# Loading the weights of a recommendation tower two units at a time, in rows of 8 KB

### Which function is being tuned?

```python
e = jnp.stack([tbl_0[ids[:, 0]], ..., tbl_7[ids[:, 7]]], axis=1)        # 1024 x 8 x 1024
t = jnp.tanh(relu(e[:, not_idx] @ Wn1 + bn1) @ Wn2 + bn2)
iv = e.at[:, not_idx, :].set(t)
def pair_fuse(pairs, W1, b1, W2, b2):
    v = jnp.concatenate([iv[:, pairs[:, 0]], iv[:, pairs[:, 1]]], axis=-1)
    return relu(v @ W1 + b1) @ W2 + b2
and_out = pair_fuse(and_pairs, Wa1, ba1, Wa2, ba2)                      # 2 pairs
or_out = pair_fuse(or_pairs, Wo1, bo1, Wo2, bo2)                        # 1 pair
z = (and_out.sum(1) + or_out.sum(1) + einsum('bfh,f->bh', iv, remaining)) / count
h = maximum(concatenate([z, dense_ctx], 1) @ W_top1 + b_top1, 0)
h = maximum(h @ W_top2 + b_top2, 0)
y = h @ W_top3
```

### What does the change do?

From unit 8 on, one transfer brings units u and u + 1 (u even, up to 66) into two neighbouring slots of the ring; unit 68 is loaded alone. On the host the two units are stored side by side, so that each partition's row is one run of 8 KB in the chip's memory and in the ring. The transfer waits until both slots are free, and the splits of both units wait for the semaphore of the first slot, that is for the whole transfer. Everything else stays.

```diff
--- before.py
+++ after.py
@@ -59,6 +59,9 @@
 STAGE_UNITS = [len(s[2]) for s in STAGES]
 FIRST_UNIT = [sum(STAGE_UNITS[:i]) for i in range(len(STAGES))]
 UNITS = sum(STAGE_UNITS)
+
+
+PAIRED = range(RAW, UNITS - 1, 2)
 
 SUMS = [1 + max(r for u in us for r in u.results[:len(u.slots)]) for _, _, us in STAGES]
 WHOLE = {}
@@ -274,6 +277,12 @@
             def load(u):
                 sp.dma_start(wraw[:, u % RAW, :], units[u, :, :]).then_inc(raw_in[u % RAW], 16)
 
+            def load_pair(u):
+
+                two = units[u:u + 2, :, :].rearrange("u p c -> (u p) c").rearrange("(p j) c -> p (j c)", j=2)
+                dst = wraw[:, u % RAW:u % RAW + 2, :].rearrange("p j c -> p (j c)")
+                sp.dma_start(dst, two).then_inc(raw_in[u % RAW], 16)
+
             sp.dma_start(num_sb[:, :], numbers).then_inc(lists_in, 16)
             load(0)
             sp.dma_start(ident[:, :], ident_in).then_inc(ident_in_sem, 16)
@@ -291,8 +300,12 @@
                 if u == REM_LOAD_AT:
                     sp.dma_start(rem[:, :], or_bias.to_broadcast([P, H])).then_inc(rem_set, 16)
 
-                sp.wait_ge(w_split, u - RAW + 1)
-                load(u)
+                if u in PAIRED:
+                    sp.wait_ge(w_split, u - RAW + 2)
+                    load_pair(u)
+                elif u - 1 not in PAIRED:
+                    sp.wait_ge(w_split, u - RAW + 1)
+                    load(u)
 
             sp.wait_ge(y_stored, 1)
             sp.dma_start(y_dram.rearrange("p o -> o p"), y_row[:, :]).then_inc(y_out, 16)
@@ -473,7 +486,8 @@
         def _(act):
             def split_w(u):
 
-                act.wait_ge(raw_in[u % RAW], 16 * (u // RAW + 1))
+                slot = u % RAW - 1 if u - 1 in PAIRED else u % RAW
+                act.wait_ge(raw_in[slot], 16 * (u // RAW + 1))
                 if u >= SPLIT:
                     act.wait_ge(unit_done, u - SPLIT + 1)
                 act.activation(wsp[:, u % SPLIT, 0, :], wraw[:, u % RAW, :], ACT.Copy).then_inc(w_hi, 1)
@@ -812,6 +826,9 @@
            a["W_top2"].reshape(1, T1 // P, P, T2).transpose(0, 2, 1, 3).reshape(1, P, UCOL)])
 
 
+    first, last = PAIRED[0], PAIRED[-1] + 2
+    units[first:last] = units[first:last].reshape(-1, 2, P, UCOL).transpose(0, 2, 1, 3).reshape(-1, P, UCOL)
+
     vectors = np.concatenate([a["L0_rec_bn2"], a["L0_rec_bo1"], a["W_top3"].reshape(-1)]).reshape(1, BIAS_COLS)
 
     numbers = np.concatenate(
```

### What does the profiler show before the change?

How to read it: one execution, slowest core, us unless ns; L and a number is a source line. 1 busy time by engine, 2 the same in 40 slices (tenths; PEclk the granted TensorE clock), 3 DMA queues, 4 the chain that set the end, 5 groups by cost and what they waited for, 6 DMA issues and landing times.

```text
span 176.9 us, 2691 instructions; the slowest of 8 cores (169.2 to 176.9 us)
## 1 busy us (share of the span) xinstructions
PE 163.0 (92%) x1030; PEld 147.1 (83%) x1030; DVE 114.9 (65%) x147; ACT 104.9 (59%) x138; POOL 28.1 (16%) x26
## 2 busy tenths in 40 slices
PE   6839999999995299999999999999999999999984
PEld 5519999998883288999999888889999988888982
DVE  3125797809904668375655799887686559999730
ACT  2224767329505876957656977773553389777621
POOL 0830028400020200404234250110000000000000
PEclk9996999999999879999999999999999999999999
DMA  4999999899999999864646379999999966898000
GB/s 38 307 255 319 290 320 250 252 312 353 336 275 295 318 295 282 297 217 154 204 138 211 129 215 263 331 323 251 359 349 328 345 217 226 253 274 286 26 0 0
DMA packets 13240, 43.75 MB, mean 247 GB/s; under 512 B 2650, under 2 KB 2779, under 8 KB 13100
## 3 DMA queue, kind: packets, MB, share of 16 engines
q1 hardware_dynamic: 10604, 38.34, 68.2%
q0 software_dynamic: 2624, 5.25, 12.8%
HBM read 47.77 MB, written 0.00 MB: 270 GB/s over the span
## 4 chain that ended last, share of the span: by engine, by line
PE 68%; DMA 20%; DVE 5%; ACT 3%; issue 3%; POOL 0%; DVEq 0%; ACTq 0%; POOLq 0%
DMA wraw<-units 15%; PE acc_ps L456 11%; PE acc_ps L457 11%; PE acc_ps L458 11%; PE acc_ps L386 10%; PE acc_ps L387 10%; PE acc_ps L388 10%; PE fill_ps L359 6%; DMA rows<-tables,lists 3%; DVE wsp L670 3%; ACT wsp L479 1%; DMA num_sb<-numbers 1%; ACT rows L563 1%; PE acc_ps L450 1%; DVE rows L707 0%
## 5 line engine op out<-in xcount | busy, mean ns | idle before, releaser
L670 DVE TENSOR_TENSOR wsp<-wraw,wsp 128x1024 fp32r<-128x1024 f32 x69 | 82.9, 1222 | 41.1 <-ACT wsp L479 40.5
L479 ACT ACTIVATE wsp<-wraw 128x1024 fp32r<-128x1024 f32 x69 | 72.1, 1059 | 46.9 <-DMA wraw<-units 27.4
L386 PE MATMUL acc_ps<-X,wsp 128*128 128x256 f32 x192 | 55.9, 291 | 0.0
L387 PE MATMUL acc_ps<-X,wsp 128*128 128x256 f32 x192 | 54.8, 286 | 0.0
L388 PE MATMUL acc_ps<-X,wsp 128*128 128x256 f32 x192 | 54.8, 285 | 0.0
L456 PE MATMUL acc_ps<-wsp,X 128*128 128x512 f32 (+1 forms) x114 | 44.1, 387 | 0.1
L457 PE MATMUL acc_ps<-wsp,X 128*128 128x512 f32 (+1 forms) x114 | 43.0, 377 | 0.0
L458 PE MATMUL acc_ps<-wsp,X 128*128 128x512 f32 (+1 forms) x114 | 42.8, 376 | 0.0
L386 PEld LDWEIGHTS acc_ps<-X,wsp 128*128 128x128 f32 x192 | 37.3, 194 | 0.6 <-issue 0.5
L387 PEld LDWEIGHTS acc_ps<-X,wsp 128*128 128x128 f32 x192 | 37.4, 195 | 0.1
L388 PEld LDWEIGHTS acc_ps<-X,wsp 128*128 128x128 f32 x192 | 37.3, 194 | 0.0
(11 more groups left out here) (70 smaller groups left out, 60.9 us busy)
## 6 DMA issues: line engine op xcount, KB each, us to landing
wraw<-units SPq DMA_DIRECT2D x69, 512.0 KB, 9.8
bias<-vectors SPq DMA_DIRECT2D x1, 1152.0 KB, 19.2
rem<-and_bias POOLq DMA_DIRECT2D x2, 512.0 KB, 10.0
rem<-or_bias SPq DMA_DIRECT2D x1, 512.0 KB, 23.5
pair<-dense SPq DMA_DIRECT2D x1, 324.0 KB
rows<-tables,lists POOLq DMA_INDIRECT x10, 13.6
rem<-tables,lists POOLq DMA_INDIRECT x8, 4.8
ident<-ident_in SPq DMA_DIRECT2D x1, 72.0 KB, 5.7
```

The costliest lines, as they stand in the source:

```text
L386: pe.matmul(out, w[:, 0, :], x[:, :, 0, :], start=first, stop=False)
L387: pe.matmul(out, w[:, 0, :], x[:, :, 1, :], start=False, stop=False)
L479: act.activation(wsp[:, u % SPLIT, 0, :], wraw[:, u % RAW, :], ACT.Copy).then_inc(w_hi, 1)
L670: dve.tensor_tensor(wsp[:, u % SPLIT, 1, :], wraw[:, u % RAW, :], wsp[:, u % SPLIT, 0, :].bitcast(f32), ALU.subtract).then_inc(w_split, 1)
```

### What were the times without the change?

| | |
|---|---|
| time, median of 3 runs | 180.66 us |
| the profiled execution's own time | 178.72 us |
| its span on the slowest core (5); all cores | 176.9 us; 169.2 to 176.9 us |
| granted TensorE clock, by core | 0.971 to 0.990 |
| TensorE busy | 163.0 us (92%) |
| VectorE / ScalarE / GpSimd busy | 114.9 / 104.9 / 28.1 us |
| DMA moved | 43.75 MB, mean 247 GB/s |
| ScalarE's splits waiting for a unit to land | 27.4 us in 15 waits, longest 7.0 |
| SyncE's loads waiting for VectorE to free a slot | 117.8 us in 60 waits |
| the chain that ended last | PE 68%, DMA 20% (units 15%), DVE 5%, ACT 3% |

### Did it help?

New time over old: 1.0212, so slower.

The changed kernel took 184.96 us (median of 5 runs, 181.97 to 190.8) beside 179.24 us of the kernel before (178.05 to 181.81). In some executions the cores of a die, or of both, show a lower granted clock and the time is some per cent longer; ratios, means and mean spans of several runs are taken without these, medians with them. The changed kernel stands at 1.0212 of before, 95% interval 1.0123 to 1.0301. The profiled execution took 182.46 us, its slowest core 180.7 us. In the profiled executions the mean span of the eight cores is 178.8 us, beside 174.4 us before, so that nearly every core is later, not the slowest alone.

The account below looks back on a forecast made before the run. The weight-unit stream was taken to set the end in few places, TensorE being busy 163.0 of 176.9 us. 180.66 + 1.5 + 0.5 - 0.8 = 181.9 us, lowered to 181.4 for possibly hidden late arrival; range 177.5 to 184.5.

Parts of the forecast that it names:

- Unit 16 waits for unit 17: Between 50 and 62 us: unit 16 counts as landed only with unit 17, making the copies and TensorE 1.5 us later.
- Packets of twice the size move 5% more: Ten paired units needed by 57 us: 8 KB rows go as single packets, estimated 5% gain, 0.8 us back.
- The strongest way to the other side: Full stretches: packets move 15% more, units 3 us earlier by 57 us, time 176.5 us; over 2% faster had chance 0.18.
- In the stages between: Between the early stretch and the end: TensorE doesn't idle, has up to five split units in hand; no loss counted.
- The wait for two free slots: Half a unit less under way, some 0.8 us; matters at the end, where unit 68 lands at 165.58 us; 0.5 us counted.

### Why was the prediction right in its direction and wrong in its place?

The kernel with pairs took 1.0212 of the time before (1.0123 to 1.0301). The main cause is the loading in pairs in the stages where the splits run at about the rate of the loads, the OR layer (from unit 24) and the summed layers (from unit 48): a unit can be split only when its partner has landed too, and a pair is asked for only when two slots are free. With pairs only from unit 24 on the kernel took 1.0193 of before (1.0031 to 1.0355), with pairs only up to unit 23 it took 0.998 (0.9937 to 1.0022). The size of the rows isn't the cause: with two 4 KB-row transfers issued together, and both splits waiting for both, the kernel took 1.044 (1.0211 to 1.0669). Of the two parts of pairing the joint landing was the dearer one there: with a wait of each split for its own unit the mean of three runs was 179.8 us, with the joint wait the mean of two was 185.6 us.

The prediction was 181.4 us, that is 0.7 us more than before or 1.004 of it, with a range of 177.5 to 184.5 and chances of 0.62 for a change within 2% and 0.20 for slower by more. The loss was 1.0212, some 3.8 us, on the 2% line with an interval on both sides of it. Two of the five runs (181.97 and 182.46 us) lie in the range, and the median of all five (184.96 us) just above it. That the runs come near the forecast owes more to the width of the range than to the sum, whose terms went as follows:

- Unit 16 waits for unit 17, which puts the copies behind it, and with them TensorE, 1.5 us later. The wait is there, but the net effect at this place was not a loss: on the slowest core of each kernel the copies began at 57.83 us instead of 60.20, and TensorE was busy for 10.14 us of the stretch from 50 to 62 us instead of 6.57. In the mean of the cores the first tanh input was read at 54.2 us instead of 55.5. Only part of that is the pairs' doing, as two other kernels that loaded these units singly had it at 54.5 and 54.7 us.
- Packets of twice the size move 5% more, 0.8 us back. No measurement stood behind the 5%, and none bears it out: in the windows of 5 us between 20 and 160 us with a DMA share of at least 0.97 (135 and 123 windows of all cores) the engines moved 311 GB/s per full share before and 312 GB/s after. What the units gained early fits another reason: their larger packets took more of the same engines. Between 36 and 44 us, with the engines full, each of the two queues got as many packets through as the other, before (485 of GpSimd's queue and 486 of the units' in the mean of the cores) and after (345 and 348). But after, those of the units were of 8 KB, so that GpSimd's queue moved 60 GB/s instead of 95 and the units' queue 259 instead of 221. The Trainium skill, DMA: Bandwidth & Descriptors, section Queues, rings and completion order, states that each DMA engine takes turns between its queues packet by packet. The trace agrees, with these equal counts. The units' stream thus ran ahead: the row that starts the sum goes behind the units on their queue, and GpSimd's next issue, which waits for it, came at 46.7 us in the mean instead of 49.4 us.
- The strongest way to the other side had packets move 15% more, and units arrive 3 us earlier by 57 us. By the prediction's own spacing, ten units at 1.54 us, 15% is 2.3 us; no such rate was seen.
- "In the stages between, TensorE doesn't idle and has up to five split units in hand, so I count nothing there." This is the step that failed, and it holds most of the loss. That TensorE doesn't idle in a stretch says nothing of how much of the ring is left at its end. In the OR layer a unit costs TensorE 1.36 us (the splits follow each other at that distance while loads keep up, from 103.41 to 110.21 us before), while the loads landed 1.4 to 1.7 us apart, 1.58 us in the mean (splits that waited for them at 113.70 to 120.00 us before), so the stage lives on its lead. Before, the lead lasted: TensorE had no gap from 100 to 125 us on the slowest core. With pairs only from unit 24 on, a pair asked for at 108.22 us landed at 120.31 us, and TensorE lost 3.39 us from 120 to 125 us. The second half of the OR layer grew from 10.5 to 11.4 us in the mean of the cores with all units in pairs, that of the summed layers from 9.8 to 11.8 us, where I had counted nothing. Between these two, from OR's last result to the first of the summed layers, another 1.7 us were lost (36.7 to 38.4 us), which is the place of the wait for the sum, below.
- The wait for two free slots, half a unit, of which I put 0.5 us on the end. With transfers in pairs but each split waiting for its own unit the kernel took 1.0194 of before (1.0055 to 1.0333), and its mean span was 1.4 us longer. So this term was larger than my 0.5 us. By the mean span it is the smaller part of pairing, by the ratio it could be nearly all of the changed kernel's loss.
- Not foreseen: VectorE stands before the running sum of unpaired fields until its last gather is in. That wait grew from 4.9 to 9.0 us in the mean, and while it lasts the splits and thus the loads stop (43 GB/s in one slice). On seven of eight cores of the changed kernel, the slowest too, the chain that ended last goes through it and only then through a late unit load. From OR's last result to the first of the summed layers those seven took 38.3 to 39.7 us and the one that waited 3.1 us took 35.2 us, so the wait isn't free. But it is not the main cost. With the sum added later and nearly no wait, pairs took 183.05 us and single loads 179.58 us (means of three and four runs on one chip), 3.5 us apart and so about as far as the two kernels of the prediction. With pairs only up to unit 23 the wait was 7.0 us, and the time was unchanged.

What stays open: how the loss with 8 KB rows falls between the joint landing and the wait for two slots, as the two were parted only with 4 KB rows. Nor is it shown whether 8 KB rows make a joint landing cheaper: all in pairs they stood at 1.021 (1.012 to 1.030), two 4 KB-row transfers with the joint wait at 1.044 (1.021 to 1.067); the intervals overlap, and the two didn't run side by side. How much of the joint landing's cost is the later landing itself and how much the slots that come free later because of it wasn't separated, and neither was what the wait for the sum costs on top of late pairs. Nor is it priced what the lower granted clock adds where TensorE has stood (0.75 of full speed between 120 and 125 us, above, and 0.6 in slice 38 of the changed kernel, against full speed there before).

### What carries over to other kernels?

When two loads are joined, the first counts as landed only with the second, and the price is paid where the consumer runs at the loader's rate. Look in the trace for the stretch in which the ring drains, compare the distance of two landings there (here 1.6 us) with the distance of two uses (1.36 us), and count the lead that is left, instead of reading the stages where nothing waits as free. Rows of 8 KB instead of 4 KB brought no rate here with the engines full (311 and 312 GB/s); they only shifted the share towards their queue, which is felt by whatever waits on the other one. Where a pair is wanted all the same: up to unit 23 pairs cost nothing here (0.998 of before). The last eight of these units belong to AND's first layer, in which TensorE takes 2.9 us a unit (its splits started at 130.80, 133.68 and 136.56 us before, in the layer's second half). That this longer distance covers the later landing is likely and wasn't tested by itself.

### What did the runs show of the hardware that I had not expected?

With the engines full, two queues shared the DMA engines by the count of their packets, not by bytes. Between 36 and 44 us, in the mean of eight cores, GpSimd's queue and the units' queue moved 485 and 486 packets before, and 345 and 348 with 8 KB rows. In bytes GpSimd's queue thus fell from 95 to 60 GB/s. In all three kernels with early 8 KB rows it had 60 to 69 GB/s in this stretch, in the five whose units came in 4 KB rows there 93 to 105 GB/s, while the total rate of full engines didn't move.

What that delayed were the embedding rows on GpSimd's queue and the first bias addition behind them, not the second. From issue to GpSimd's next issue the first took 16.7 us instead of 11.1 in the mean of the cores, the second 11.1 us in both kernels, so the median of the two on the page of the profile (13.9 instead of 10.0 us on the slowest core) hides what happened. GpSimd's timeline on the slowest core, before:

```profile
61.00 0.90 POOL L332 DMA_DIRECT2D rem<-and_bias  x1 [9.31 <-DMA rem<-and_bias]
71.95 2.01 POOL L305 DMA_INDIRECT rem<-tables,lists  x1 [10.05 <-DMA rem<-and_bias]
```

and after; the wait in each row is that for the addition issued before it:

```profile
66.59 0.90 POOL L345 DMA_DIRECT2D rem<-and_bias  x1 [17.72 <-DMA rem<-and_bias]
76.94 1.64 POOL L318 DMA_INDIRECT rem<-tables,lists  x1 [9.46 <-DMA rem<-and_bias]
```
